# A graph-attention kernel: the masked scores stay in PSUM, and the diagonal is taken tile by tile

### What does this kernel compute?

```python
u = jnp.einsum('bid,bjd->bij', h, h) / temper
a = jax.nn.softmax(u, axis=-1)
delta = a * adjacency_matrix
attn = delta / (jnp.sum(delta, axis=-1, keepdims=True) + 1e-10)
hl = h @ wl.T + b_l
hs = h @ ws.T + b_s
hr = h @ wr.T + b_r
diag_a = jnp.diagonal(attn, axis1=1, axis2=2)
ctx = (jnp.einsum('bij,bjd->bid', attn * upper, hl) + diag_a[..., None] * hs
       + jnp.einsum('bij,bjd->bid', attn * lower, hr))
mean = ctx.mean(-1, keepdims=True)
var = ctx.var(-1, keepdims=True)
o = (ctx - mean) / jnp.sqrt(var + LN_EPS) * g + beta
h = jax.nn.relu(o)
```

### Which lines change?

The mask writes its product over the exponentials in the score bank instead of into `e_sb` in SBUF. The rounding of E, its low part and its diagonal read the bank. The diagonal of a tile is taken right behind its low part by one operation of 128 columns with an accumulated output, in place of one multiplication and one reduction over all four tiles; these two had stood behind the last e_low of a step, in steps 0 and 1 ahead of the last three evacuations and further on in steps 2 and 3. The attention of a tile, which overwrites the bank, waits for that tile's diagonal.

```diff
                 def attend(i):
+                    pe.wait_ge(diag_done, at(it, s, i + 1, FOUR))
                     dst = u_ps[i][:, 0:EXT]
...
                 def round_e(i):
                     act.wait_ge(masked, at(it, s, i + 1, FOUR))
-                    act.activation(et_hi[:, i, :], e_sb[:, i, :], ACT.Copy).then_inc(et_hi_done, 1)
+                    act.activation(et_hi[:, i, :], u_ps[i][:, :], ACT.Copy).then_inc(et_hi_done, 1)
...
                     dve.wait_ge(exp_done, at(it, s, t + 1, FOUR))
-                    dve.tensor_tensor(e_sb[:, t, :], u_ps[t][:, :], adj_sb[g][:, t, :],
+                    dve.tensor_tensor(u_ps[t][:, :], u_ps[t][:, :], adj_sb[g][:, t, :],
                                       ALU.mult).then_inc(masked, 1)
 
                 def e_low(i):
                     dve.wait_ge(et_hi_done, at(it, s, i + 1, FOUR))
-                    dve.tensor_tensor(et_lo[:, i, :], e_sb[:, i, :], et_hi[:, i, :].bitcast(F32),
+                    dve.tensor_tensor(et_lo[:, i, :], u_ps[i][:, :], et_hi[:, i, :].bitcast(F32),
                                       ALU.subtract).then_inc(et_lo_done, 1)
+                    dve.scalar_tensor_tensor(out=diag_junk[:, i, :], in0=u_ps[i][:, i * P:(i + 1) * P], scalar=1.0,
+                                             in1=ident[:, :], op0=ALU.mult, op1=ALU.mult,
+                                             accum_out=e_diag[:, i:i + 1]).then_inc(diag_done, 1)
...
-                def diagonals():
-
-                    dve.wait_ge(masked, at(it, s, TILES, FOUR))
-                    dve.tensor_tensor(diag_junk[:, :, :], diagonal_blocks, ident[:, :].unsqueeze(1).to_broadcast([P, TILES, P]),
-                                      ALU.mult).then_inc(diag_cut, 1)
-                    dve.wait_ge(diag_cut, at(it, s, 1, ONE))
-                    dve.tensor_reduce(e_diag[:, :], diag_junk[:, :, :], mybir.AxisListType.X, ALU.add).then_inc(diag_done, 1)
...
                 def finish(i):
                     if i == 0:
-                        dve.wait_ge(diag_done, at(it, s, 1, ONE))
+                        dve.wait_ge(diag_done, at(it, s, TILES, FOUR))
```

More of the change, by code:

```diff
@@ L42, in build_digcn @@
     OPS = layers * W_COLS + 2 * n_rows
-    MERGED = (True, True, False, False)
+    MERGED = (True,True,False,False)
     UNIT_BLOCKS = {(t, k): slice(KB * k, KB * (k + 1)) for t in range(TILES) for k in range(3)}
@@ L159, in build_digcn @@
         rows_dram = nc.dram_tensor("rows_dram", [2, 2 * n_rows], F32, kind="Internal").ap()
-        flat_e = e_sb[:, :, :].rearrange("p t n -> p (t n)")
-        diagonal_blocks = flat_e.rearrange("p (b c) -> p b c", c=P)[:, 0:TILES * TILES:TILES + 1, :]
         mean_b = x_norm[:, :, :].rearrange("p t n -> p (t n)")[:, 0:n_rows]
@@ L191, in build_digcn @@
         masked = sem("masked")
-        diag_cut = sem("diag_cut")
         diag_done = sem("diag_done")
@@ L940, in step @@
                         x_variance(next_b)
-                    diagonals()
                     evacuate(0, 2)
```

### What did one profiled run look like?

One profiled execution on the slowest core, in us unless ns is written; L12 is line 12 of the kernel. 1 busy time (PEld: TensorE's weight loads), 2 busy tenths in 40 slices (PEclk: granted clock), 3 DMA queues, 4 the chain that ended last, 5 costly groups with the idle time before them and its releaser, 6 DMA issues.

```text
span 1195.0 us, 17535 instructions
## 1 busy us (share of the span) xinstructions
PE 1168.4 (98%) x6593; PEld 1108.0 (93%) x6593; DVE 953.2 (80%) x1872; ACT 489.7 (41%) x985; POOL 586.3 (49%) x573
## 2 busy tenths in 40 slices
PE   8999999999999999999999999999999999999997
PEld 6999989999999999999999999999999999999996
DVE  6778986689876898769977599876988769875688
ACT  4346423354243543444434443335333453235432
POOL 3684363643635446444454445553464443644236
PEclk9999999999999999999999999999999999999999
DMA  7421312013121031211312112211212203110010
GB/s 242 157 65 53 115 53 80 19 53 115 54 80 37 36 115 53 80 36 50 101 53 80 36 63 88 65 68 36 89 61 80 69 20 115 37 54 1 1 53 27
DMA packets 43475, 80.48 MB, mean 67 GB/s; under 512 B 6912, under 2 KB 24832, under 8 KB 43392
## 3 DMA queue, kind: packets, MB, share of 16 engines
q1 hardware_dynamic: 43104, 78.98, 20.0%
q10 hardware_dynamic: 288, 0.39, 0.1%
HBM read 66.72 MB, written 12.64 MB: 66 GB/s over the span
## 4 chain that ended last, share of the span: by engine, by line
PE 77%; DVE 17%; ACT 2%; POOL 2%; issue 2%; DMA 0%; DVEq 0%; POOLq 0%
PE u_ps L394 15%; PE u_ps L396 14%; PE u_ps L395 14%; PE rot_ps L396 10%; PE rot_ps L394 10%; PE rot_ps L395 10%; DVE et_lo L794 6%; DVE e_sb L789 3%; DVE u_ps L806 3%; DVE proj L839 3%; PE u_ps L484 2%; PE rot_ps L491 2%; POOL hw_lo L1108 1%; ACT u_off L613 1%; DVE u_ps L803 1%
## 5 line engine op out<-in xcount | busy, mean ns | idle before, releaser
L394 PE MATMUL rot_ps<-op_hi 128*128 128x384 f32 (+1 forms) x1008 | 349.7, 347 | 0.0
L396 PE MATMUL rot_ps<-op_hi,op_lo 128*128 128x384 f32 (+1 forms) x1008 | 346.1, 343 | 0.0
L395 PE MATMUL rot_ps<-op_lo,op_hi 128*128 128x384 f32 (+1 forms) x1008 | 345.5, 343 | 0.0
L839 DVE TENSOR_TENSOR proj<-rot_ps,bias 128x384 f32<-128x384 f32 (+1 forms) x336 | 188.1, 569 | 83.5 <-PE rot_ps L396 83.4
L1108 POOL TENSOR_TENSOR hw_lo<-proj,hw_hi 128x768 fp32r<-128x768 f32 x96 | 161.9, 1693 | 119.5 <-ACT hw_hi L625 119.5
L590 ACT ACTIVATE u_off<-u_ps 128x128 f32<-128x128 f32 (+1 forms) x128 | 41.8, 329 | 396.6 <-PE u_ps L396 396.6
L395 PEld LDWEIGHTS rot_ps<-op_lo,op_hi 128*128 128x128 f32 x1008 | 189.5, 188 | 6.5
L394 PEld LDWEIGHTS rot_ps<-op_hi 128*128 128x128 f32 x1008 | 189.5, 188 | 6.5
L396 PEld LDWEIGHTS rot_ps<-op_hi,op_lo 128*128 128x128 f32 x1008 | 189.2, 188 | 5.6
L1103 POOL TENSOR_TENSOR hw_lo<-proj,hw_hi 128x384 fp32r<-128x384 f32 x64 | 71.6, 1129 | 219.9 <-ACT hw_hi L618 219.9
L1120 POOL TENSOR_TENSOR dg<-et_hi,tri 128x256 fp32r<-128x256 f32 x128 | 114.9, 897 | 105.7 <-PE u_ps L396 105.4
(11 more groups left out here) (92 smaller groups left out, 2097.5 us busy)
## 6 DMA issues: line engine op xcount, KB each, us to landing
x<-x_dram SPq DMA_DIRECT2D x16, 768.0 KB, 4.7
out_dram<-z SPq DMA_DIRECT2D x64, 192.0 KB, 1.9
x_norm<-x_dram SPq DMA_DIRECT2D x15, 768.0 KB, 4.3
xt_sb<-x_t_dram SPq DMA_DIRECT2D x15, 768.0 KB, 4.5
adj_a<-adj_t_dram SPq DMA_DIRECT2D x8, 1024.0 KB, 5.3
adj_b<-adj_t_dram SPq DMA_DIRECT2D x8, 1024.0 KB, 5.2
x_norm<-rows_dram SPq DMA_DIRECT2D x15, 512.0 KB, 3.7
x<-w_t_dram SPq DMA_DIRECT2D x4, 576.0 KB, 6.3
```

Source lines behind the costliest of these rows:

```text
L394: pe.matmul(dst, a_hi, b_hi, start=first and m == 0, stop=False)
L395: pe.matmul(dst[:, 0:b_lo.shape[1]], a_hi, b_lo, start=False, stop=False)
L396: done = pe.matmul(dst, a_lo, b_hi, start=False, stop=last and m == n - 1)
L839: dve.tensor_tensor(blocks(proj[:, t, 0:W_COLS], which), blocks(bank(it, s, "P", t, k)[:, 0:count * P], slice(0, count)), blocks(bias[:, l ...
```

### How fast was the old version?

| | before |
|---|---|
| median of 3 runs | 1196.08 us (1195.61 to 1196.75) |
| profiled execution: its own time, its span | 1196.75 us, 1195.0 us |
| TensorE products busy | 1168.4 us (98%) |
| VectorE busy | 953.2 us (80%) |
| GpSimd busy | 586.3 us (49%) |
| ScalarE busy | 489.7 us (41%) |
| granted TensorE clock, share of full speed | 0.998 |

### Did it help?

The kernel now needs 1.6% less time.

| | before | after |
|---|---|---|
| median of 4 runs on the same chip | 1196.36 us (1195.61 to 1196.75) | 1177.66 us (1177.54 to 1177.77) |
| span of the profiled execution | 1195.0 us | 1176.0 us |
| TensorE products busy | 1168.4 us | 1162.3 us |
| span less TensorE busy | 26.6 us | 13.7 us |

The ratio is 0.9844, with a 95% interval of 0.9827 to 0.9862. The kernel became 18.7 us faster, more than twice the 8.1 us that were forecast, and outside the range.

What follows compares the result with a forecast made beforehand. TensorE, busy 1168.4 of 1195.0 us, was taken as the bound. Low parts 2.9 us earlier less 1.4 for diagonals, partly lost, gave 6 to 9 us over eight pairs, perhaps one more from attention: 1188.0 us, range 1184.5 to 1194.5.

Steps and rivals of the forecast that it cites:

- the low part would fall to 0.68 us: VectorE, third step of a pair: reading PSUM saves 1.61 us on the first and 1.27 on the last two, 2.9 together.
- four diagonals would cost 1.4 us there: VectorE, third step: diagonals move ahead of the last evacuations, each 0.28 us plus 0.08 for reading the accumulator.
- part of the net would be lost: Third step: of 1.5 us net, some goes as evacuations wait for their products, leaving 0.7 to 1.1 us per pair.
- the transposes' wait is 10.1 us: TensorE, third step, line 491: transposes of h wait for VectorE's evacuations 8 times, about 1.26 us per pair.
- the attention's small waits: TensorE's waits in the attention: perhaps one more microsecond beyond the 6 to 9 us over eight pairs.
- only the 26.6 us outside TensorE's busy time can be won: Whole span: no product is taken away, so only TensorE's idle 26.6 us can shrink, part of it in start-up and tail.
- with no relief the diagonals would slow the kernel: Third step: evacuations delayed 1.4 us in each of eight pairs, near 1207 us; slower by over 0.2% had chance 0.08.

### Why was the prediction right in its mechanism and wrong in its sum?

E is the masked exponentials of the scores, and its low part, which VectorE forms for each tile of 128 rows, is what rounding leaves over. The main cause of the gain is that this low part, with both inputs in SBUF, was held up while GpSimd worked on SBUF, and that it isn't with one input in PSUM, so that TensorE no longer waits behind it. It fell from 1184 ns on the mean (674 to 2300) to 681 (677 to 686). With E kept in PSUM and the diagonal in its old form (read from the rounded E in SBUF) the kernel took 1177.82 us, the time of the whole change (1177.66); with the diagonal taken tile by tile and E left in SBUF it took 1238.26. And with E left in SBUF but GpSimd's subtractions and triangles cut to 8 columns, the low part took 684 ns in the median and the kernel 1175.96 us. No run separates GpSimd's reads of SBUF from its writes.

The timeline of before shows how a hold-up looks: GpSimd's subtraction ran from 399.18 to 401.02 us, and the low part that began at 399.27 ended at 401.56, 0.54 us behind it, though it takes 0.68 by itself. Nearly all of its work came after GpSimd's. The Trainium skill has this as a rule ("SBUF — State Buffer", Who interferes with whom): a VectorE instruction with two SBUF inputs contends with a GpSimd instruction that reads SBUF, the ports that the two share are an exclusive lock, the order of issue decides who is blocked, and a tensor_tensor with at most one SBUF input doesn't contend. By that rule the mask (one input in PSUM) was never held up and the low part was; the trace agrees, with 673 to 693 ns for the mask and 674 to 2300 for the low part before.

Which of the two goes first can hang on very little. In the third and fourth step of each pair before, a subtraction of GpSimd begins 0.03 us ahead of the third low part. Two of these sixteen cases, GpSimd's subtraction in the timeline:

```profile
403.00 2.11 POOL L1108 TENSOR_TENSOR hw_lo<-proj,hw_hi 128x768 fp32r<-128x768 f32 x1 [1.98 <-ACT hw_hi L625]
...
441.28 1.55 POOL L1108 TENSOR_TENSOR hw_lo<-proj,hw_hi 128x768 fp32r<-128x768 f32 x1 [1.98 <-ACT hw_hi L625]
```

The low part beside each, in the view of its tile over that stretch (duration in ns three times, then its start):

```profile
L794 DVE TENSOR_TENSOR et_lo<-e_sb,et_hi x1: 675/675/675, 403.0 to 403.0; 128x512 fp32r<-128x512 f32 x1
...
L794 DVE TENSOR_TENSOR et_lo<-e_sb,et_hi x1: 2066/2066/2066, 441.3 to 441.3; 128x512 fp32r<-128x512 f32 x1
```

In eight cases the third low part waited the subtraction out (2.06 to 2.07 us). In the other eight it took 0.68, GpSimd took 0.56 longer, and the fourth low part waited it out instead (2.03). TensorE's wait at the transposes followed: 1.81 us from start to start in the four pairs of the first kind, 1.25 in the other four. After the change all eight are gone.

Point by point:

- That the low part would fall to 0.68 us, 2.9 us less in a third step: right. In the pair that the forecast read, from the start of the first low part to the end of the evacuation that the transposes waited for (VectorE's copy that frees their bank), the stage took 6.85 us before and 4.71 after, 2.14 less: by the starts 2.98 saved on the low parts, less 0.83 for the four diagonals. In the four pairs in which the third low part waited, it took 7.41 before.
- That four diagonals would cost 1.4 us there, from a duration of 0.28 and a read of 0.08 each: mis-sized. Both durations were right (280 and 83 ns), but VectorE's instructions overlap: the next began 0.20 to 0.21 us after the diagonal did, so the four cost 0.83.
- That part of the net would be lost, as evacuations in between must wait for their products, leaving 0.7 to 1.1 us per pair: wrong. In the pair read, the evacuation that ended 1.5 us after the first transposes had begun now ends 0.6 us ahead of them, and the wait is gone altogether; none of the evacuations between the low parts waited for its products.
- That the transposes' wait is 10.1 us, 1.26 per pair, and that no more can be won there: wrong. 12.0 us came back, where the forecast counted 6 to 9. A product lasts 0.27 to 0.34 us in the records and the next follows 0.11 or 0.17 us after it, so a wait begins while the last product still counts as busy. In the gaps between starts the eight waits were 1.25 or 1.81 us, where 0.11 is usual.
- That the attention's small waits hold perhaps one more microsecond: the largest miss. They gave back 6.8 us, so that of the 10.7 us by which the sum fell short 5.8 lie here and 4.9 at the transposes. The view of waits had 3.3 for them (1.9 for GpSimd's triangles and 1.4 for the low part), 0.35 to 0.5 us each; the rest was hidden under products that still counted as busy. In the fourth step no transposes stand ahead of the attention, and it began 1.05 to 1.63 us before the last low part ended; after the change it begins 1.3 us behind that end. In the first two steps it had begun 7.5 and 8.8 us behind it, so that nothing was to be won there. With E in PSUM in the fourth step alone the kernel took 1189.00 us, 7.9 less than before; in the third step alone it took 1184.80, 12.1 less.
- That only the 26.6 us outside TensorE's busy time can be won: the same error. Of the 19.0 us by which the span fell, 12.9 came from there and 6.1 from the "busy" 1168.4.
- That with no relief the diagonals would slow the kernel, to 1207 us: this didn't come, as the low part was freed. The nearest run, with the diagonal taken tile by tile from SBUF, was slower as that says, but by far more, 1238.26 us: there the diagonal itself is held up (0.81 us where it takes 0.28), and TensorE's clock was at half speed after the longer wait.

One attention wait of before in PE's timeline shows how the hidden part is to be read:

```profile
443.43 0.44 PE L394 MATMUL u_ps<-hw_hi,et_hi 128*128 128x386 f32 x1
443.71 0.34 PE L395 MATMUL u_ps<-hw_lo,et_hi 128*128 128x384 f32 x1
443.89 0.34 PE L396 MATMUL u_ps<-hw_hi,et_lo 128*128 128x386 f32 x1
444.57 0.44 PE L394 MATMUL u_ps<-hw_hi,et_hi 128*128 128x386 f32 x1 [0.35 <-DVE et_lo L794]
444.85 0.34 PE L395 MATMUL u_ps<-hw_lo,et_hi 128*128 128x384 f32 x1
```

The wait is given as 0.35 us. By the starts, 444.57 less 443.89, it is 0.68 where 0.18 is usual, so 0.50 are lost, and 0.1 more behind it, as the next product begins 0.28 us later and not 0.18. The product at 443.43 also has 0.28 behind it, and no wait is marked there at all.

VectorE was waiting on GpSimd, and GpSimd on VectorE. In the fourth step before, the two operations that form the triangles of E's diagonal blocks beside the last two low parts took 1.18 us each:

```profile
442.79 1.18 POOL L1120 TENSOR_TENSOR dg<-et_hi,tri 128x256 fp32r<-128x256 f32 x1
443.93 1.18 POOL L1120 TENSOR_TENSOR dg<-et_lo,tri 128x256 fp32r<-128x256 f32 x1
445.07 0.74 POOL L1120 TENSOR_TENSOR dg<-et_hi,tri 128x256 fp32r<-128x256 f32 x1
```

The third, with no low part beside it, took 0.74. So the change also made the triangles come sooner, which the attention waits for; how the 6.8 us divide between the triangles and the low part itself no run shows.

### What carries over to other kernels?

When one instruction of VectorE has a wide spread of durations in the view of its tile (674 to 2300 ns here) and another of the same shape with an input in PSUM has none, look at what GpSimd runs beside the slow ones; moving one input to PSUM won that time on both engines here (GpSimd's busy time fell from 586.3 to 544.7 us, and VectorE's from 953.2 to 868.1). Moving GpSimd's work elsewhere in time was not run. Size TensorE's waits by the gaps between the starts of its products, not by its idle time: here the idle time held 12.9 us of 19.0. And price a short VectorE instruction by the distance to the next start, not by its duration.

### What did the runs show of the hardware beside this?

- A wait of TensorE can cost more than its own length. In the kernel with E in SBUF and the diagonal taken tile by tile from it, the gap at the transposes reached 3.5 us from start to start, and behind it the granted clock was 0.50 of full speed (1.2 of the two levels 1.2 and 2.4 GHz) for 3.4 or 6.8 us; the attention's products then came 0.32 us apart and not 0.17. In the kernel before, whose longest gap there was 1.81 us, the clock stayed at 1.00 through the loop.
- Reading E from PSUM also made ScalarE's rounding quicker, 592 ns on the mean against 622, and writing the mask's product there made the mask dearer, 691 against 680. Neither was on the path: with both as before and only GpSimd's operations cut short, the same 12.0 and 6.8 us of gaps went.
